# Weighting, running sums and g rows in one stage of 50 steps, with the carried sums added to 125 gathered rows at its end

## The diff under test

The stage of weighting and scans is taken out, and the stage of 50 steps does their work. In each step VectorE weights one group (125 x 512 values, `alpha` of a head repeated over 64 features), and makes the running sums edge by edge: four `scalar_tensor_tensor` operations, each of which multiplies the row of the edge before by `same` and adds its own weighted row, and waits for the one before. They stand between the other VectorE operations of the step. The sums go to a new ring of buffers, `run5`, and are stored to a new table, `run_rows`; ScalarE normalises from `run5` into `gbuf`. No carry is added in the steps. At the end the carried sums are added to one row per partition, the last one with the partition's first node (`fix_idx`): these 125 rows are gathered from `run_rows` and `xd_rows`, go through both normalisations by themselves, and are scattered over their places in `g_rows` and `x1_rows`. A reduction and two small operations in the setup form `fix_idx`.

```diff
+                link(V.tensor_reduce(small[0:EP, 7:8], first[:, :], X, ALU.add))
+                link(V.scalar_tensor_tensor(out=small[0:EP, 15:16], in0=small[0:EP, 7:8], scalar=-1.0,
+                                            in1=sc[1][:, 0:1], op0=ALU.add, op1=ALU.add))
+                link(V.tensor_copy(fix_idx[:, :], small[0:EP, 15:16]))
...
-            def act_apply(self, act, step, n, tiles_):
+            def act_apply(self, act, step, n, tiles_, to_of=None):
                 x_of, _, lag, items = self.sets[n]
                 if not step.back(lag).on(items):
                     return
                 act.wait_ge(self.s_shift, self.count(step))
                 xb, p, par = x_of(step.back(lag)), self.parts, step.ring(2)
+                to = xb if to_of is None else to_of(step.back(lag))
                 for t in tiles_:
                     at = self.at[n] + t
-                    ins = nc.scalar.activation(xb[:, t, :], xb[:, t, :], ACT.Identity,
+                    ins = nc.scalar.activation(to[:, t, :], xb[:, t, :], ACT.Identity,
                                                scale=self.r[0:p, par, at:at + 1], bias=self.nb[0:p, par, at:at + 1])
                 ins.then_inc(self.s_done_a[n], 1)
...
-        FC = 16
-        BY_VECTOR = (0, 3, 6)
-        by_feature = edge_feat[0:EP, :].rearrange("p (j f) -> p f j", f=F)
-        s_v, s_vd, s_f, s_cy = (sem(n) for n in ("weighted", "weighted_here", "summed", "carry_ready"))
-
-        def weigh(eng, c):
-
-            v = by_feature[:, c * FC:(c + 1) * FC, :]
-            head = c * FC // FO
-            w = alpha[:, :].rearrange("p (j h) -> p h j", h=HEADS)[:, head:head + 1, :]
-            return eng.tensor_tensor(v, v, w.to_broadcast([EP, FC, EJ]), ALU.mult)
-
-        def sum_runs(dve, s_done, c):
-
-            with dve.Fori(0, FC // 4) as b:
-                for u in range(4):
-                    v = by_feature[:, bass.ds(b * 4 + (c * FC + u), 1), :].rearrange("p a j -> p (a j)")
-                    nc.vector.tensor_tensor_scan(v, same[:, :], v, 0.0, ALU.mult, ALU.add).then_inc(s_done, 1)
-
-        with nc.Block() as block:
-            @block.gpsimd
-            def _(pool):
-                for c in range(F // FC):
-                    if c not in BY_VECTOR:
-                        weigh(nc.gpsimd, c).then_inc(s_v, 1)
-
-            @block.vector
-            def _(dve):
-                for n, c in enumerate(BY_VECTOR):
-                    weigh(nc.vector, c).then_inc(s_vd, 1)
-                    dve.wait_ge(s_vd, n + 1)
-                    sum_runs(dve, s_f, c)
-                    for other in range(c + 1, (BY_VECTOR + (F // FC,))[n + 1]):
-                        dve.wait_ge(s_v, other - n)
-                        sum_runs(dve, s_f, other)
-                dve.wait_ge(s_cy, 1)
-                nc.vector.tensor_copy(carry[:, :], bank[0][0:EP, 0:F])
-
-            @block.tensor
-            def _(pe):
-
-                pe.wait_ge(s_f, F)
-                nc.tensor.matmul(bank[0][0:EP, 0:F], carry_lhs[:, :], edge_feat[0:EP, (EJ - 1) * F:EJ * F], start=True,
-                                 stop=True).then_inc(s_cy, 1)
-
-
-
-
         take = carve()
-        gbuf, dbuf = take(EP, U, QT * F), take(EP, U, QT * F)
+        gbuf, dbuf, run5 = (take(EP, U, QT * F) for _ in range(3))
+        fix5 = take(EP, 2, F)
         ring_g = Ring("g_stored", unit=32)
-        s_tot, s_gain, s_gg, s_uu = (sem(n) for n in ("total", "gained", "g_ready", "u_ready"))
-
-        norm5 = Norm("norm5", EP, [(lambda it: tiles(gbuf, it), QT, 1, EG), (lambda it: tiles(dbuf, it), QT, 3, EG)])
+        s_wt, s_run, s_cy, s_fix5, s_fixd = (sem(n) for n in (
+            "weighted", "run_summed", "carry_ready", "fix_rows_moved", "fix_row_step"))
+        s_gain, s_gg, s_uu = (sem(n) for n in ("gained", "g_ready", "u_ready"))
+
+        ring_run = ring_fill
+        ring_run.unit = 32
+
+        norm5 = Norm("norm5", EP, [(lambda it: tiles(run5, it), QT, 1, EG), (lambda it: tiles(dbuf, it), QT, 3, EG)])
+
+        normf = Norm("normf", EP, [(lambda it: fix5, 2, 0, 2)])
 
         with nc.Block() as block:
             @block.sync
...
                     if it.on(EG):
                         after(sp, ring_out.of(it), ring_out.before(it))
                         move_edges(sp, tiles(dbuf, it), edge_rows(xd_dram, it.n * QT, QT), ring_in.of(it))
+                    it = step.back(1)
+                    if it.on(EG):
+                        sp.wait_ge(s_run, QT * (it.n + 1))
+                        move_edges(sp, edge_rows(run_dram, it.n * QT, QT), tiles(run5, it), ring_run.of(it))
                     it = step.back(2)
                     if it.on(EG):
                         sp.wait_ge(s_gg, it.n + 1)
...
                 run_steps(sp, body, EG + 4, EG)
                 ring_g.wait_all(sp, EG)
                 ring_out.wait_all(sp, EG)
+                ring_run.wait_all(sp, EG)
+
+            @block.gpsimd
+            def _(pool):
+                at = bass.IndirectOffsetOnAxis(ap=fix_idx[:, 0:1], axis=0)
+                nc.gpsimd.indirect_dma_start(out=fix5[:, 1, :], out_offset=None, in_=xd_dram, in_offset=at)\
+                    .then_inc(s_fix5, 16)
+                ring_run.wait_all(pool, EG)
+                pool.wait_ge(s_fix5, 16)
+                nc.gpsimd.indirect_dma_start(out=fix5[:, 0, :], out_offset=None, in_=run_dram, in_offset=at)\
+                    .then_inc(s_fix5, 16)
+                ring_g.wait_all(pool, EG)
+                pool.wait_ge(s_gg, EG + 1)
+                pool.wait_ge(s_fix5, 32)
+                nc.gpsimd.indirect_dma_start(out=g_dram, out_offset=at, in_=fix5[:, 0, :], in_offset=None,
+                                             bounds_check=E - 1, oob_is_err=False).then_inc(s_fix5, 16)
+                ring_out.wait_all(pool, EG)
+                pool.wait_ge(normf.s_done_v[0], 2)
+                nc.gpsimd.indirect_dma_start(out=x1_dram, out_offset=at, in_=fix5[:, 1, :], in_offset=None,
+                                             bounds_check=E - 1, oob_is_err=False).then_inc(s_fix5, 16)
+                pool.wait_ge(s_fix5, 64)
 
             @block.vector
             def _(dve):
                 V = nc.vector
 
+                def sum_run(it, t):
+
+                    j = it.n * QT + t
+                    after(dve, s_run, j)
+                    here, v = tiles(run5, it)[:, t, :], edge_feat[0:EP, bass.ds(j * F, F)]
+                    if it.known and j == 0:
+                        ins = V.tensor_copy(here, v)
+                    else:
+                        last = tiles(run5, it)[:, t - 1, :] if t else tiles(run5, it.back(1))[:, QT - 1, :]
+                        ins = V.scalar_tensor_tensor(out=here, in0=last, scalar=same[:, bass.ds(j, 1)], in1=v,
+                                                     op0=ALU.mult, op1=ALU.add)
+                    ins.then_inc(s_run, 1)
+
                 def body(it):
                     done = it.back(2)
                     g, u = tiles(gbuf, done), tiles(dbuf, done)
-                    if it.on(EG):
-                        after(dve, ring_g.of(it), ring_g.before(it))
-                        for t in range(QT):
-                            j = it.n * QT + t
-                            ins = V.scalar_tensor_tensor(out=tiles(gbuf, it)[:, t, :], in0=carry[:, :],
-                                                         scalar=first[:, bass.ds(j, 1)],
-                                                         in1=edge_feat[0:EP, bass.ds(j * F, F)], op0=ALU.mult, op1=ALU.add)
-                        ins.then_inc(s_tot, 1)
                     if it.back(1).on(EG):
-                        dve.wait_ge(s_tot, it.back(1).n + 1)
+                        dve.wait_ge(s_run, QT * (it.back(1).n + 1))
                     if it.back(3).on(EG):
                         dve.wait_ge(s_uu, it.back(3).n + 1)
                     if norm5.on(it):
                         norm5.dve_stats(dve, it)
+                    if it.on(EG):
+                        v = edge_feat[0:EP, bass.ds(it.n * QT * F, QT * F)].rearrange("p (k f) -> p k f", f=FO)
+                        w = alpha[:, bass.ds(it.n * QT * HEADS, QT * HEADS)].rearrange("p (k a) -> p k a", a=1)
+                        V.tensor_tensor(v, v, w.to_broadcast([EP, QT * HEADS, FO]), ALU.mult).then_inc(s_wt, 1)
                     if done.on(EG):
                         dve.wait_ge(norm5.s_done_a[0], done.n + 1)
                         V.tensor_tensor(g, g, bcast(bc["gamma"], EP, QT), ALU.mult).then_inc(s_gain, 1)
+                    if it.on(EG):
+                        dve.wait_ge(s_wt, it.n + 1)
+                        after(dve, ring_run.of(it), ring_run.before(it))
+                        sum_run(it, 0)
                     if norm5.on(it):
                         norm5.dve_shift(dve, it)
                     if done.on(EG):
                         dve.wait_ge(s_gain, done.n + 1)
```

(47 more changed lines are left out.)

## The computation

```python
alpha = expe / denom[dst]
msg = feat[src] * alpha[:, :, None]                       # weighting, 2 heads of 64 features
out = jax.ops.segment_sum(msg, dst, num_segments=N)       # sums over the edges of a node
x = out.reshape(N, HEADS * FOUT) + bias
g = gamma * (x - mean(x)) * rsqrt(var(x) + LN_EPS) + beta # the g rows
x1 = _layernorm(h + g)                                    # then a second graph layer on x1
```

## Baseline

| | us |
|---|---|
| Median of 3 runs | 2608.79 |
| Lowest and highest run | 2600.51, 2613.97 |
| The profiled execution | 2604.31 |
| Its span in the profile | 2602.7 |

### Profiler output for the unedited kernel

One profiled execution on the slowest core, in us unless ns is written; L12 is line 12 of the kernel. 1 busy time (PEld: TensorE's weight loads), 2 busy tenths in 40 slices (PEclk: granted clock), 3 DMA queues, 4 the chain that ended last, 5 costly groups with the idle time before them and its releaser, 6 DMA issues. The chain is left out here.

```text
span 2602.7 us, 38117 instructions
## 1 busy us (share of the span) xinstructions
PE 1612.8 (62%) x7126; PEld 1292.5 (50%) x7126; DVE 2161.4 (83%) x5932; ACT 1619.1 (62%) x6733; POOL 1607.5 (62%) x1313
## 2 busy tenths in 40 slices
PE   0488789888888710000017778777777777477775
PEld 0376667676777610000015656555555556466664
DVE  5468777777777779999948999999999899798896
ACT  0377777777777700188846656666665666577775
POOL 0467776767777735000038878787787784288887
PEclk9997665656566655555556555557655555677776
DMA  7434444443443300055565666555555553343332
GB/s 170 130 112 130 130 129 125 126 126 125 130 127 121 100 13 0 26 165 168 166 173 123 158 159 156 141 148 156 145 155 143 153 151 87 99 111 107 105 108 57
DMA packets 188736, 322.35 MB, mean 124 GB/s; under 512 B 77963, under 2 KB 85609, under 8 KB 188081
## 3 DMA queue, kind: packets, MB, share of 16 engines
q1 hardware_dynamic: 101380, 231.98, 28.0%
q0 software_dynamic: 87200, 88.94, 16.8%
HBM read 167.73 MB, written 128.18 MB: 114 GB/s over the span
## 5 line engine op out<-in xcount | busy, mean ns | idle before, releaser
L845 POOL DMA_INDIRECT arena<-in_x,idx x400 | 572.4, 1431 | 153.4 <-issue 105.4
L639 PE MATMUL bank<-w_ut,arena 128*128 128x129 f32 (+1 forms) x1968 | 520.7, 411 | 0.0
L609 PE MATMUL bank<-ident,arena 128*128 128x128 f32 (+1 forms) x1184 | 271.4, 382 | 321.0 <-DVE arena L516 253.5
L639 PEld LDWEIGHTS bank<-w_ut,arena 128*128 128x128 f32 (+1 forms) x1968 | 406.0, 288 | 92.9 <-issue 84.2
L470 DVE BATCH_NORM_STATS2 norm_st<-arena 128x6 f32<-128x256 f32 (+1 forms) x1084 | 387.6, 418 | 36.7 <-DMA arena<-in_x 27.4
L548 ACT ACTIVATE arena<-arena,norm_nb,norm_r 128x128 f32<-128x128 f32 (+1 forms) x990 | 401.0, 481 | 15.3 <-DVE norm_nb L522 15.3
L625 ACT ACTIVATE arena<-bank 128x512 f32<-128x512 f32 (+1 forms) x296 | 169.9, 591 | 349.6 <-PE bank L609 333.5
L609 PEld LDWEIGHTS bank<-ident,arena 128*128 128x128 f32 (+1 forms) x1184 | 203.0, 200 | 345.5 <-DVE arena L516 253.8
L1299 POOL DMA_INDIRECT edge_feat<-x_rows,idx x200 | 304.9, 1524 | 61.0 <-issue 61.0
L1299 POOL DMA_INDIRECT edge_feat<-g_rows,idx x200 | 262.5, 1313 | 92.9 <-POOL idx L1293 47.5
L1526 POOL DMA_INDIRECT out_rows<-arena,idx x200 | 270.4, 1352 | 77.6 <-issue 72.7
(11 more groups left out here) (240 smaller groups left out, 4151.3 us busy)
## 6 DMA issues: line engine op xcount, KB each, us to landing
out_rows<-arena SPq DMA_DIRECT2D x98, 512.0 KB
arena<-c_rows SPq DMA_DIRECT2D x50, 512.0 KB, 4.0
arena<-in_x POOLq DMA_DIRECT2D x50, 512.0 KB
arena<-in_x SPq DMA_DIRECT2D x48, 512.0 KB
xs_rows<-arena SPq DMA_DIRECT2D x50, 224.0 KB
xd_rows<-arena SPq DMA_DIRECT2D x50, 224.0 KB
arena<-xd_rows SPq DMA_DIRECT2D x50, 224.0 KB
g_rows<-arena SPq DMA_DIRECT2D x50, 224.0 KB
```

The costliest lines, as they stand in the source:

```text
L609: ins = nc.tensor.transpose(bank[self.t_banks[g]][:, t * p:(t + 1) * p], rows[:, t, :], ident[0:p, 0:p])
L639: ins = nc.tensor.matmul(self.h(it, t, self.width), self.xt[par][:, t * p:(t + 1) * p], self.wx[:, 0:self.width], start=False, stop=last a ...
L845: nc.gpsimd.indirect_dma_start(out=rows2[:, p2, k * F:(k + 1) * F], out_offset=None, in_=x, in_offset=bass.IndirectOffsetOnAxis(ap=idx2[:, ...
```

## Timing with the edit

The edit saved 3.7% of the run time.

| | before | after |
|---|---|---|
| Median, us | 2609.93 (4 runs) | 2510.78 (4 runs) |
| Lowest and highest run, us | 2600.51, 2613.97 | 2507.80, 2517.75 |
| Profiled execution, us | 2604.31 | 2517.75 |
| Its span, us | 2602.7 | 2515.8 |
| The stages that the change touches, us | 376.6 (952.19 to 1328.82) | 276.3 (967.55 to 1243.83) |

The changed kernel takes 0.9629 of the time of before (95% interval 0.9595 to 0.9663), 99 us less between the medians. The spans of the two profiled executions are only 87 us apart, because the profiled execution after is the slowest of its four and had reached the changed stages 15 us later, through code that the change hardly touches: from 400 to 800 us its granted TensorE clock was 0.53, before 0.59. The touched stages alone became 100.3 us shorter, close to the 99 us between the medians.

A forecast was written before the change was run, and what follows sets the result against it. VectorE was taken to bound both touched stages: 2608.8 - 140 (weighting stage) + 42 (50 longer steps) + 8 (corrected rows) + 1 (setup) = 2520 us; the forecast was 2522 us, range 2500 to 2552.

The forecast's parts named there:

- That VectorE sets the fused step: Stage of 50 steps: VectorE bounds it, busy 38.77 of 40 us before; ScalarE's 3.7 us a step fits under 5.4.
- The fear that the extra store or the chained sums might draw a step out to 7.2 us: Fused steps: beyond 7.2 us each the kernel ends slower, about 2620 us at 7.4; chance of slower 0.03.
- That all 140 us leave: Separate weighting stage, 952.19 to 1092.15 us: all 140.0 us of it leaves the path.
- The growth of a step: Each of 50 fused steps: 0.61 + 1.46 - 1.05 - 0.18 = 0.84 us longer, to 5.4; 42 us in all.
- The weighting: In each fused step: a 125x512 weighting on VectorE costs 0.61 us when it needn't wait for its neighbour.
- the four sums: In each fused step: the running sums that replace the carry additions cost 1.46 us together.
- the parting of beta from the addition: In each fused step: the first pair of sums separates gamma, beta and the addition, giving back some 0.18 us.
- Two sums at 0.45 us, two at 0.28: In each fused step: two positions pay 0.35 us plus about 0.10 for waiting; the other two sums cost about 0.28.
- The tail and the setup: Behind the last step, about sixteen small operations and a scatter for corrected rows add some 8 us; setup adds 1 us.

## Looking back

### Why the prediction was right, and where its terms were off

The forecast was 2522 us within 2500 to 2552; the kernel took 2510.8 us against 2609.9, a ratio of 0.9629 (0.9595 to 0.9663).

**The main cause.** VectorE bounds both stages, before and after, and the change takes work and waiting out of its line: the stages last 276.3 us in place of 376.6. The parts add up as follows, with a step of the loop taken for all 50.

| What changed in VectorE's line | us |
|---|---|
| The separate stage of weighting and scans leaves (from 952.19 to 1092.15) | -140.0 |
| Weighting and four sums in each step: 50 x (0.59 + 1.43) | +101.0 |
| Four carry additions leave each step: 50 x 1.05 | -52.5 |
| Beta, gamma and shift no longer wait for their neighbours: 50 x (0.19 + 0.10) | -14.5 |
| Tail with the 125 corrected rows (10.45 for 4.91) | +5.5 |
| Sum | -100.5 |
| Measured in the traces | -100.3 |

Eight of the 50 steps are written out in place of looped, and a full one of these lasts 5.10 us in place of 5.24, so agreement to 0.2 us is closer than this working is.

The carry additions were tested by themselves: with four of them put back into each step, their results unread, the kernel took 2567.8 us, 57 more.

**That VectorE sets the fused step** was right, as those 57 us show. It is busy 38.11 of 40 us, ScalarE 28.50, and ScalarE's waits of 1000 to 1210 us are all for VectorE. The fear that the extra store or the chained sums might draw a step out to 7.2 us did not come true: the DMA share rose from 0.56 to 0.65, no engine waited for it, and a step takes 5.24 us.

**That all 140 us leave** was right, but what they consisted of was not asked. Fifteen of them were the net loss by the GpSimd parts that were meant to help VectorE and blocked it: with all weighting on VectorE and the rest as before, the stage took 124.8 us and the kernel 13 us less (2593.5 against 2607.0).

**The growth of a step** was the term that was mis-sized: 0.84 us forecast, 0.68 measured in the loop, which is 8 us over 50 steps. The weighting (0.61 forecast, 0.59 measured), the four sums (1.46 and 1.43) and the parting of beta from the addition (0.18 and 0.19) were close, and make 0.06 of the difference. Left out was that gamma's row used to end just ahead of a shift that waits for ScalarE's reciprocal; in one step of before the reciprocal ended at 1157.53 us and the shift began at 1157.56. With the weighting and a sum in front, the reciprocal is there 0.78 us ahead of the shift, and gamma and shift cost 0.10 us less.

**Two sums at 0.45 us, two at 0.28.** The total came out partly by luck, as its parts missed in both directions: the forecast had what waits for a sum begin a fixed 0.10 us after that sum's own 0.35. In the loop the last sum starts 0.51 us after the third, 0.06 more than forecast, and the statistics 0.39 after the last sum, 0.06 less. In steps written out a chained sum starts 0.38 after the one before. Between other operations a sum costs 0.26. That the spreading matters was shown with the same work in another order: with the four sums back to back at the end of a step the kernel took 2543.2 us, 32 more than with them spread out.

**The tail and the setup.** 8 us were forecast for the corrected rows and the tail is 5.5 us longer, as the corrected rows begin beside the last normalisation and its stores, which alone took 4.91 us before; the setup's three small operations take 0.36, 0.16 and 0.15 us, for which 1 us had been set. The forecast's own sum was 2520 us; the 2 us from there to 2522 had no term. The steps (8 us), the tail (2.5) and a little of the setup are more than the 9 us by which the kernel came out below the sum; the rest lies within the spread of the runs, whose median before was itself 1 us above the one that the sum started from.

**Was fusing needed?** With the row order in a stage by itself, its sums chained in a loop, the kernel took 2599.7 us, which cannot be told from the kernel before with confidence (ratio 0.9980, 0.9957 to 1.0003). With the same stage written out without a loop it took 2570.1 us, 35 faster than the kernel before beside it (2605.5). So the 140 us could have become 103 without fusing, which is about a third of the gain. The largest part, 52.5 us less 5.5 of the tail, came with the carry additions out of the steps, which does not need fusing either. What is left for the fusing itself is some 16 us (100.3 - 37.1 - 52.5 + 5.5), an estimate from these figures: no run had the separate written-out stage together with the moved carry.

### What to carry to other kernels

Price an operation by its place in the engine's line, from start to start: here the same 125x128 operation cost 0.26 us between others, 0.38 chained, 0.51 to 0.61 chained in a loop. Where one engine sets a stage, look for work that touches few rows but is done on all (200 additions that changed only each partition's first node), and move it to the end. And before counting a second engine as help, check whether the first one's operations grow while it runs.

### What the runs showed of the hardware

- VectorE stood blocked while GpSimd worked, both with operations of two SBUF inputs: a scan of 0.58 us took up to 11.2, as long as a GpSimd operation, and taking GpSimd's 62 us of work onto VectorE made the stage 15 us shorter.
- A chained sum waited longer in a loop, where VectorE's queue carries register operations too: 0.17 us of idle time in the changed kernel, with one for each sum in the loop (168), 0.27 in the looped stage of its own, with about two (301 for 168 sums), and none noted where that stage was written out and all was constant. Whether the register operations are the cause, and which part is the address and which the value waited for, stays open.
- The Trainium skill, page "VectorE: DVE Perf Modes", section "The DRAIN you can't avoid", says of a row of copies that it took the same time with a semaphore after each as with one after the last only. In this kernel waiting does cost, and the measurement decides: beta's row, 0.68 us long, is followed after 0.60 us by an operation that does not need it and after 0.79 us by one that waits for it.
- The time at which the weighting stage began varied from 946.7 to 967.9 us between the kernels' profiled executions, through nearly the same code, with mean granted TensorE clocks of 0.53 to 0.59 of full speed from 400 to 800 us; stages are better compared by their own length than by spans.
